# Two-layer decoder: the first attention's key and value projections moved into its norm, and the second MoE's first expert moved ahead of the transposed routing weights

## The diff under test

The context and the key and value weights are loaded ahead of x. PE computes the keys between the norm's means and its variances, and the values before and behind the spread of the inverse deviations, in other PSUM banks. DVE copies the keys within the norm, ACT the values at its end; POOL expands three units' keys within the norm and stays one more unit ahead. Tanh of the gates moves from ACT's first place to the end of PROJ0. In the second MoE the stage barrier RT1 is gone: the first expert's hidden products come ahead of the transposes of the routing weights, which go to PSUM banks 4 and 5, and the sums in banks 4 to 7 are opened behind them. DVE waits for the loaded routing rows just ahead of its multiplication with them.

```diff
         def _(sp):
+            sp.dma_start(c0T[:], a["ctx0T"]).then_inc(ld_x, 16)
+            sp.dma_start(wkv0T[:], a["L0_xattn_WkvT"]).then_inc(ld_x, 16)
             for c in range(NC):
                 sp.dma_start(xT[:, c, :], a["xT"].rearrange("(c p) t -> c p t", p=P)[c]).then_inc(ld_x, 16)
             sp.dma_start(wq0T[:], a["L0_xattn_WqT"].rearrange("(c p) o -> p c o", p=P)).then_inc(ld_in, 16)
-            sp.dma_start(c0T[:], a["ctx0T"]).then_inc(ld_in, 16)
-            sp.dma_start(wkv0T[:], a["L0_xattn_WkvT"]).then_inc(ld_in, 16)
...
             route_store(ro2, rT2, scratch[E0:E0 + E1, :], E1)
             for j in range(4):
                 load_routing(j, j)
-            end_stage(sp, ST_RT1)
...
-            for t in range(ST_N0, ST_ATT0):
-                end_stage(pool, t)
...
-            expand_keys(0)
-            expand_keys(1)
             pool.memset(vx[:], 0.0).then_inc(p0["vz"], 1)
+            pool.wait_ge(p0["ke"], 2 * NC)
+            for u in range(3):
+                expand_keys(u)
             pool.wait_ge(p0["vz"], 1)
+            pool.wait_ge(p0["ve"], HB)
             expand_values(0)
+            for t in range(ST_N0, ST_ATT0):
+                end_stage(pool, t)
             for s in range(U0 + 1):
-                if s + 2 < U0:
-                    expand_keys(s + 2)
+                if s + 3 < U0:
+                    expand_keys(s + 3)
...
             low_weights(moe1, ms1, 0, 0, True)
-            end_stage(pool, ST_RT1)
...
         def _(act):
             act.wait_ge(made, 20)
-            act.wait_ge(ld_small, 96)
-            act.activation(gates[:], graw[:], ACT.Tanh).then_inc(gate_s, 1)
-
...
             norm("n0", None)
+            for b in range(0, B, 2):
+                act.wait_ge(p0["v"], b // 2 + 1)
+                act.activation(v0[:, b:b + 2, :], PS[0:S, (0, 1, 6, 7)[b // 2], :].rearrange("p (b n) -> p b n", b=2),
+                               ACT.Copy).then_inc(p0["ve"], 1)
             end_stage(act, ST_N0)
 
             for c in range(NC):
                 for h in range(2):
                     act.wait_ge(p0["q"], c * 2 + h + 1)
-                    act.activation(q0T[:, c, half(h)], PS[:, c * 2 + h, 0:HALF], ACT.Copy).then_inc(p0["qe"], 1)
-            for b in range(0, B, 2):
-                act.wait_ge(p0["v"], b // 2 + 1)
-                act.activation(v0[:, b:b + 2, :], PS[0:S, b // 2, :].rearrange("p (b n) -> p b n", b=2),
-                               ACT.Copy)
+                    act.activation(q0T[:, c, half(h)], PS[:, c * 2 + h, 0:HALF], ACT.Copy)
+            act.wait_ge(ld_small, 96)
+            act.activation(gates[:], graw[:], ACT.Tanh).then_inc(gate_s, 1)
             end_stage(act, ST_PROJ0)
...
                         gate(m, ms, n, k, first and k < 2)
+                        if first and k == 1:
+                            keep_routing()
                         if not (first and k == 0):
                             high_act(m, ms, n - 1, (k - 1) % 8, first and k < 5)
                         if q == 0 and not (final and j == count - 1):
-                            high_weights(m, ms, v + 1, (j + 1) % 4, turn0 + (j + 1) // 4 + 1, first and j < 3, each)
+                            high_weights(m, ms, v + 1, (j + 1) % 4, turn0 + (j + 1) // 4 + 1, first and j < 3, 48 if first and j == 0 else each)
...
             act.wait_ge(ro2["lg"], 1)
-            act.activation(sc2[:], PS[0:S, 0, 0:B * E1].rearrange("p (b e) -> p b e", e=E1), ACT.Sigmoid).then_inc(ro2["sig"], 1)
-            for h in range(2):
-                act.wait_ge(ro2["t"], h + 1)
-                act.activation(rT2[:, half(h)], PS[0:E1, 2 + h, 0:HALF], ACT.Copy).then_inc(ro2["te"], 1)
-            end_stage(act, ST_RT1)
+            act.activation(sc2[:], PS[0:S, 6, 0:B * E1].rearrange("p (b e) -> p b e", e=E1), ACT.Sigmoid).then_inc(ro2["sig"], 1)
+            def keep_routing():
+                for h in range(2):
+                    act.wait_ge(ro2["t"], h + 1)
+                    act.activation(rT2[:, half(h)], PS[0:E1, 4 + h, 0:HALF], ACT.Copy).then_inc(ro2["te"], 1)
...
-            dve.wait_ge(ld_x, 16 * NC)
-            norm("n0", xT, hT)
-            end_stage(dve, ST_N0)
+            dve.wait_ge(ld_x, 64)
+            centre("n0", xT)
             for c in range(NC):
                 for h in range(2):
                     dve.wait_ge(p0["k"], c * 2 + h + 1)
-                    dve.tensor_copy(k0T[:, c, half(h)], PS[:, 4 + c * 2 + h, 0:HALF])
+                    dve.tensor_copy(k0T[:, c, half(h)], PS[:, 4 + c * 2 + h, 0:HALF]).then_inc(p0["ke"], 1)
+            inverse_roots("n0")
+            scale("n0", xc, hT)
+            end_stage(dve, ST_N0)
             end_stage(dve, ST_PROJ0)
...
+                    if first and k in (0, 2):
+                        dve.wait_ge(ms["ld"][k // 2], 64)
                     dve.tensor_tensor(m["act"][:, k % 4], m["aw"][:, k % 2], m["wb"][:, slot, half(q)], ALU.mult).then_inc(ms["aw"], 1)
...
             dve.tensor_tensor(wn2[:], wf2[:], wi2[:, :, None].to_broadcast([S, B, E1]), ALU.mult).then_inc(ro["wt"], 1)
             for c in range(NC):
                 dve.scalar_tensor_tensor(xT[:, c], R[:, c], gates[:, 3:4], xT[:, c], ALU.mult, ALU.add)
-            end_stage(dve, ST_RT1)
-            dve.wait_ge(ms1["ld"][0], 64)
             slices(moe1, ms1, 0, 4, True, True)
...
-            norm("n0", xT)
+
+            def values_in(k, bank):
+                for i in range(2):
+                    last = mm(PS[0:S, bank, i * D:(i + 1) * D], c0T[:, toks(2 * k + i)], wkv0T[:, D:2 * D], start=True, stop=True)
+                last.then_inc(p0["v"], 1)
+            means(xT)
+            for c in range(NC):
+                for h in range(2):
+                    mm(PS[:, 4 + c * 2 + h, 0:HALF], wkv0T[:, c * P:(c + 1) * P], c0T[:, half(h)],
+                       start=True, stop=True).then_inc(p0["k"], 1)
+            variances("n0")
+            pe.wait_ge(ns["xc"], 2)
+            values_in(0, 0)
+            values_in(1, 1)
+            pe.wait_ge(p0["ke"], 2 * NC)
+            spread("n0")
+            values_in(2, 6)
+            values_in(3, 7)
             end_stage(pe, ST_N0)
 
-            pe.wait_ge(ld_in, 80)
+            pe.wait_ge(ld_in, 48)
             for c in range(NC):
                 for h in range(2):
                     for i in range(NC):
                         last = mm(PS[:, c * 2 + h, 0:HALF], wq0T[:, i, c * P:(c + 1) * P], hT[:, i, half(h)],
                                   start=(i == 0), stop=(i == NC - 1))
                     last.then_inc(p0["q"], 1)
-            for c in range(NC):
-                for h in range(2):
-                    mm(PS[:, 4 + c * 2 + h, 0:HALF], wkv0T[:, c * P:(c + 1) * P], c0T[:, half(h)],
-                       start=True, stop=True).then_inc(p0["k"], 1)
-            for b in range(0, B, 2):
-                pe.wait_ge(p0["qe"], b // 2 + 1)
-                for i in range(2):
-                    last = mm(PS[0:S, b // 2, i * D:(i + 1) * D], c0T[:, toks(b + i)], wkv0T[:, D:2 * D], start=True, stop=True)
-                last.then_inc(p0["v"], 1)
             end_stage(pe, ST_PROJ0)
...
                         hidden(m, ms, n, k, j, va + j, q, first and k < 2)
+                        if first and k == 1:
+                            routing_turned()
+                            open_sums()
                         if not (first and k < 2):
                             down(m, ms, n - 2, k - 2, (j - 1) % 4, q)
...
             def open_sums():
+                pe.wait_ge(ro2["sig"], 1)
+                pe.wait_ge(ro2["te"], 2)
                 for b in range(4, 8):
                     mm(PS[:, b, 0:HALF], zerob[:, 0:P], zerob[:], start=True, stop=False)
...
             end_stage(pe, ST_R1)
-            route(ro2, h1, wr, E1, wn2)
-            end_stage(pe, ST_RT1)
+            for b in range(B):
+                for c in range(NC):
+                    last = mm(PS[0:S, 6, b * E1:(b + 1) * E1], h1[:, c, toks(b)], wr[:, c, :], start=(c == 0), stop=(c == NC - 1))
+            last.then_inc(ro2["lg"], 1)
+
+            def routing_turned():
+                pe.wait_ge(ro2["wt"], 1)
+                for h in range(2):
+                    for j in range(HB):
+                        last = pe.transpose(PS[0:E1, 4 + h, j * S:(j + 1) * S], wn2[:, h * HB + j, :], ident[0:S, 0:S])
+                    last.then_inc(ro2["t"], 1)
             pe.wait_ge(ms1["hl"], 1)
-            open_sums()
             slices(moe1, ms1, 0, 4, True)
```

More of the change, by code:

```diff
@@ L267, in flamingo @@
         ns = {k: sem(f"norm_{k}") for k in ("mean", "xc", "sq", "var", "ms", "sd", "rs", "bc")}
-        p0 = {k: sem(f"l0_{k}") for k in ("q", "qe", "k", "v", "kx", "o", "vz")}
+        p0 = {k: sem(f"l0_{k}") for k in ("q", "k", "ke", "v", "ve", "kx", "o", "vz")}
         ATT = ("s", "mx", "sub", "exp", "sum", "rec", "norm", "t", "pte", "pv", "pve")
@@ L305, in flamingo @@
```

(27 more changed lines are left out.)

## The program it belongs to

```python
x = x + jnp.tanh(g_xattn[0]) * _L0_xattn_ref(_layernorm(x), ctx_512, Wq, Wkv_expand, Wout)
x = x + jnp.tanh(g_ffn[0])   * _L0_ffn_ref(_layernorm(x), ...)        # 8 experts, top 1
x = x + jnp.tanh(g_xattn[1]) * _L1_xattn_ref(_layernorm(x), ctx_512, ...)
x = x + jnp.tanh(g_ffn[1])   * _L1_ffn_ref(_layernorm(x), ...)        # attention, then 32 experts, top 8

# _L0_xattn_ref: keys and values come from the context, not from the normalised x
qp = q @ Wq.T
k, v = jnp.split(latent_kv @ Wkv_expand.T, 2, axis=-1)
...
# _L1_ffn_ref, its MoE
router_scores = jax.nn.sigmoid(t @ Wr)
_, idx = jax.lax.top_k(router_scores + expert_bias[None, :], TOPK)
w = jnp.take_along_axis(router_scores, idx, axis=1)
w = w / jnp.sum(w, axis=-1, keepdims=True)
wfull = jnp.zeros((T, E)).at[jnp.arange(T)[:, None], idx].set(w)
act = jax.nn.silu(jnp.einsum('th,ehi->tei', t, Wg)) * jnp.einsum('th,ehi->tei', t, Wu)
moe = jnp.einsum('tei,te,eih->th', act, wfull, Wd)
```

## Where the time went without the edit

| | us |
|---|---|
| time, median of three runs (lowest to highest) | 1599.77 (1599.54 to 1603.27) |
| the profiled execution's own time | 1590.53 |
| its span | 1588.8 |
| PE busy | 1470.2 (93%) |
| DVE busy | 899.7 (57%) |
| POOL busy | 781.4 (49%) |
| ACT busy | 620.0 (39%) |

### Profiler output for the unedited kernel

How to read it: one execution, slowest core, us unless ns; L and a number is a source line. 1 busy time by engine, 2 the same in 40 slices (tenths; PEclk the granted TensorE clock), 3 DMA queues, 4 the chain that set the end, 5 groups by cost and what they waited for, 6 DMA issues and landing times. The chain is left out here.

```text
span 1588.8 us, 20773 instructions
## 1 busy us (share of the span) xinstructions
PE 1470.2 (93%) x7316; PEld 1102.4 (69%) x7316; DVE 899.7 (57%) x1581; ACT 620.0 (39%) x1117; POOL 781.4 (49%) x605
## 2 busy tenths in 40 slices
PE   7898999899978999999999998978999998799998
PEld 4586565544445766766766665567988877799998
DVE  1573111255556676786776763567878774444444
ACT  2243121133341344344343342356666653333333
POOL 0760102135544897797797764057465541233332
PEclk7798999699997999999999999789999998899999
DMA  8004111611001010110110000200110001343441
GB/s 301 1 1 146 51 47 38 212 48 49 1 11 55 29 57 4 54 57 1 57 57 1 19 1 2 81 27 10 46 54 2 27 1 41 105 122 121 121 121 51
DMA packets 60317, 88.61 MB, mean 56 GB/s; under 512 B 7556, under 2 KB 44612, under 8 KB 60230
## 3 DMA queue, kind: packets, MB, share of 16 engines
q1 hardware_dynamic: 59206, 85.82, 16.9%
q0 software_dynamic: 1024, 1.64, 0.4%
HBM read 81.92 MB, written 5.41 MB: 55 GB/s over the span
## 5 line engine op out<-in xcount | busy, mean ns | idle before, releaser
L965 ACT ACTIVATE prob<-PS 121x800 f32<-121x800 f32 x192 | 158.3, 838 | 248.8 <-PE PS L1937 246.0
L1344 DVE TENSOR_REDUCE mx<-PS 128x1 f32<-128x482 f32 (+1 forms) x312 | 185.6, 649 | 44.7 <-PE PS L1917 43.5
L618 POOL TENSOR_TENSOR e_wl<-e_wf,e_wh 128x768 fp32r<-128x768 f32 x33 | 70.8, 2144 | 181.0 <-ACT e_wh L883 159.1
L695 POOL TENSOR_TENSOR hT<-hT,prob 121x800 f32<-121x800 f32 x56 | 109.3, 1951 | 66.4 <-ACT prob L965 64.3
L1916 PE MATMUL PS<-kth,qs 128*128 128x482 f32 (+1 forms) x312 | 128.6, 412 | 13.4 <-DVE kl L1337 5.8
L1952 PE MATMUL PS<-prob,kvn 121*64 121x400 f32 (+1 forms) x768 | 136.1, 503 | 0.9 <-ACT prob L965 0.9
L695 POOL TENSOR_TENSOR xc<-xc,prob 121x800 f32<-121x800 f32 x56 | 117.7, 2101 | 13.6 <-ACT prob L965 8.3
L1917 PE MATMUL PS<-kl,qm 66*128 66x482 f32 (+1 forms) x312 | 122.5, 393 | 0.0
L1934 PE MATMUL PS<-qs,kth 128*121 128x400 f32 (+1 forms) x384 | 111.6, 373 | 7.8 <-DMA qm<-nml 4.8
L1937 PE MATMUL PS<-qm,kl 66*121 66x400 f32 (+1 forms) x384 | 103.8, 352 | 0.0
L1952 PEld LDWEIGHTS PS<-prob,kvn 121*64 121x64 f32 (+1 forms) x768 | 52.3, 137 | 71.2 <-issue 68.6
(11 more groups left out here) (278 smaller groups left out, 3565.9 us busy)
## 6 DMA issues: line engine op xcount, KB each, us to landing
e_wb<-routing SPq DMA_DIRECT2D x32, 400.0 KB, 3.9
wgu<-in_L_ffn_gate_up_proj SPq DMA_DIRECT2D x8, 1024.0 KB, 14.0
krt<-in_ctx_T SPq DMA_DIRECT2D x8, 722.0 KB, 4.1
ksw<-in_ctx_Tswap SPq DMA_DIRECT2D x8, 722.0 KB, 5.7
wdn<-in_L_ffn_down_proj SPq DMA_DIRECT2D x8, 512.0 KB, 7.9
wq<-in_L_ffn_Wq SPq DMA_DIRECT2D x4, 1024.0 KB, 5.1
wo<-in_L_ffn_Wo SPq DMA_DIRECT2D x4, 1024.0 KB, 5.5
e_wf<-in_L_ffn_Wg SPq DMA_DIRECT2D x32, 128.0 KB, 2.2
```

The costliest lines, as they stand in the source:

```text
L618: pool.tensor_tensor(m["wl"][:, slot], m["wf"][:, slot], m["wh"][:, slot].bitcast(fp32), ALU.subtract).then_inc(ms["wlo"], 1)
L695: pool.tensor_tensor(acc, acc, prob[:, n % RING], ALU.add).then_inc(xb["ap"], 1)
L965: act.activation(prob[0:k, n % RING], PS[0:k, 2 * (n % 2):2 * (n % 2) + 2, 0:GC], ACT.Exp).then_inc(xb["ex"], 1)
L1344: dve.tensor_reduce(mx3[:, m, g:g + 1], PS[:, 4 + k % 3, 0:SEG[g][1]], AX.X, ALU.max).then_inc(xb["free"], 1)
```

## Forecast, written ahead of the run

The prediction had engines waiting for one another between stage barriers, none of them full. 1599.77 - 10.5 (first attention) - 5.5 (second MoE) = 1583.8 us, range 1577 to 1592.

## Measured

The edit saved 0.54% of the run time.

Measured again beside the changed kernel, the kernel before took 1601.83 us (median of 20 runs, 1595.52 to 1609.39) and the changed one 1593.05 us (20 runs, 1583.47 to 1602.50). The ratio is 0.9946 with an interval from 0.9926 to 0.9966: 8.6 us faster, 5.4 to 11.9 by the interval. The forecast was 1583.8 us.

A forecast was written before the change was run, and what follows sets the result against it.

The forecast's parts named there:

- The MoE, -5.5 us: Second MoE: first expert's hidden products run beside the routing; first down product 6.8 us sooner, less 1.3 for half clock.
- PE restarts at half clock: Second MoE, at the first down product: PE has idled 6 us by then, and the restart takes 1.3 us back.
- The terms 1356.65, 5.7 and 0.7: Second MoE's routing loads: issued from 1356.65 us, 5.7 us median to landing, about 0.7 us later than before; weighted activation near 1362.5.
- The norm's stage ends near 25.5 us, as before: Start: key and value products fill the norm's gaps; despite x issued about 1.2 us later, the stage ends near 25.5 us.
- Queries at full clock, about 6 us: Behind the first norm: queries take about 6 us at full clock, against 8.34 us mostly at half clock before.
- The first reduction 10.5 us sooner: First attention: scores at 33.5 us instead of about 42, first DVE reduction near 35.4 instead of 45.86; -10.5 us.
- the 2 us for the last copy and Tanh: Between queries and first attention's scores: the last copy and Tanh with its table load take 2 us.
- Each attention unit is a serial chain of DVE and ACT, so this carries: First attention's units: the earlier first reduction carries through the serial chain, giving the whole -10.5 us.
- Slower, if PE stays at half clock through the norm: Start: products take about 7 us more, queries end near 43.7, Tanh adds 2, MoE gains nothing: 1603 us; slower 0.02.

## Looking back

### Why the prediction was wrong

The change gained 8.6 us (5.4 to 11.9), where 16 were forecast; the direction was right, and the time of 1593.05 us lies just above the range that ended at 1592. The main cause of the gain is the second MoE: the stretch from the high part of its input to the end took 239.5 to 241.1 us in five traces with this part of the change, against 247.0 to 248.2 in six without it, and with this part alone the kernel's ratio was 0.9967 (0.9942 to 0.9993; 5.3 us, though the medians were only 1.7 us apart). With the first attention's part alone the ratio was 0.999 (0.9955 to 1.0026; 1.6 us), so that its times show no gain. The forecast had it the other way round, 10.5 us from the attention and 5.5 from the MoE. Its steps, the MoE first:

- **The MoE, -5.5 us: the mechanism held, its sizes were off and partly made up for one another.** The step was that the first hidden products run beside the routing, that the routing's loads then end last, and that PE restarts at half clock. DVE did wait for the loaded rows (6.2 us), and PE's clock was 0.50 for 4.6 us behind that. But the weighted activation came 3.75 us behind the first load's issue, where 5.7 us to landing were counted: it needs the first row alone, and the 5.7 is the median of four loads. (The terms 1356.65, 5.7 and 0.7 add up to 1363.05, not to the 1362.5 that was used.) So the first down product came 21.5 us behind the start of the stretch instead of 29.8, 8.4 us sooner where 6.8 was forecast; the stretch as a whole was 6.4 us shorter, 2.0 us less, where 1.3 was counted for the restart.
- **The norm's stage ends near 25.5 us, as before: wrong, and the first step that failed.** The queries began at 30.2 us. x came 2.4 us later where 1.2 were forecast (means at 7.55 instead of 5.13), as its loads took 4.5 us to land instead of 3.5. The larger error was the value products, which the prediction let join the norm's end without a price. At full clock, behind the queries, all four groups had taken 3.6 us; from 18.0 to 30.2 us the granted clock was 0.50, and they took 7.5 us, half ahead of the spread and half behind it, with their copies at the stage's end. With these products put back behind the queries, the queries began at 22.2 us in spite of the late x, scores at 36.4 instead of 40.3, and the products took 3.7 us; the kernel took 1590.44 us beside 1591.83 for the changed one measured with it, which is within the noise.
- **Queries at full clock, about 6 us, "since PE has been busy without a gap": wrong.** They took 7.9 us. PE was busy for all of the 7.2 us from 18.0 to 25.2 us, and the clock was at half. The full clock had been there, 0.98 from 12.1 to 18.0 us; it was lost while PE worked, and what made it fall is not settled. "TensorE: Matmul & The Clock Gate" of the Trainium skill says in "Part 1: The HAM clock gate" that half rate is the default and that activity releases it. The pace at the start agrees: the eight matmuls of the means took 4.62 us from 7.55 us and 2.95 us in the next norm, and the eight of the keys 2.95 us from 12.1 us. By that rule alone the busy PE would have kept the clock, and the row of 0.50 decides.
- **The first reduction 10.5 us sooner: too much by more than a factor of three.** It came at 42.6 us instead of 45.9, 3.3 us sooner, by the two steps above; the 2 us for the last copy and Tanh came out (38.1 to 40.3 us).
- **"Each attention unit is a serial chain of DVE and ACT, so this carries": wrong too.** From the first reduction to the last reciprocal the 16 units took 67.1 to 71.5 us in eleven traces, with DVE busy for 49.7 us in each, so that their length isn't set by DVE's and ACT's work alone. The start of the next norm's means varied more: 133.2 to 140.8 us in five traces of the old first attention, 134.6 to 135.1 in three of the new, 1.8 us sooner on average. In the first trace of each kernel the changed one was 5.6 us ahead at the last reciprocal and 1.3 us behind at these means, since PE's granted clock was half from 113 to 131 us in its trace and full in the trace of before. This was no give-back of the change: three more traces of the kernel before all have that half clock at the tail, 22.8 to 24.5 us from the last reciprocal to the means instead of 15.9. Fourteen matmuls of zeros in PE's gaps there kept the clock full, and made the kernel before faster as well (ratio 0.9929, 0.9896 to 0.9962; the changed one with them was at 0.9900).
- **Slower, if PE stays at half clock through the norm: half of it came.** The clock was at half from 18.0 us to the norm's end, but the keys were done ahead of that and the way to the first reduction was still shorter than before. The queries ended at 38.1 us, where this rival had 43.7, which the terms that it names don't give (25.5, 7 and the 8.3 of the queries before add up to 40.8).

What stays open: why the clock falls under a busy PE (nothing was run on that), and whether the new first attention meets the half clock at its tail more often (four traces of four without filling, against three of five). The same section of the Trainium skill says that one kernel's count of matmuls at half rate differs from execution to execution. The traces agree: in four of the kernel before the queries began within 0.3 us of one another, but the granted clock from 42 to 111 us was 0.86 to 0.95, and the last reciprocal came between 111.0 and 117.4 us.

### What to carry to other kernels

Work moved into a gap costs what the clock of that place makes of it: the same products took 3.6 us behind a long run of matmuls and 7.5 us in the norm, so price them by the granted clock of the stretch they move to, and look whether the stage's end waits for them. Before a stage's end in one trace is taken as the baseline, take it from several: here it varied by 7.5 us, nearly as much as the whole gain of 8.6. A barrier ahead of a stage that PE fills was worth taking away here: the first down product came 8.4 us sooner, and 6.4 us of that were left at the end.

### What the runs showed of the hardware

PE busy for 7.20 of 7.20 us was granted half clock (0.50), directly behind 5.90 us at 0.98. In all five traces with the new start the clock fell near there, between 17 and 19 us. A gap of PE of 1.3 us at the end of the first attention stood ahead of half clock that lasted until 127 to 137 us in seven of nine traces without filling, though PE was busy for 86 to 88% of the time in the windows shown; in the other two the same gap and two of 1.0 us behind it left the clock full. With the gaps cut to 0.3 us each the clock stayed full in both traces. At the kernel's start the granted clock and the pace don't agree: it reads 1.00 from 7.5 to 12.1 us, where the eight matmuls of the means took 4.62 us, and the same eight took 2.95 us in the next norm. Two loads of the context and its weights ahead of x delayed its first use by 2.4 us, nearly twice the 1.3 us by which its issue moved (0.82 to 2.08); in five traces with them that use began at 7.0 to 7.9 us, in six without at 5.1 to 5.4.
